# Attention scalars taken from rows before their norm, node rows stored partition first, the mean's scale moved into the subtraction

**Profile.** The page is one execution under the profiler, slowest core; times in us unless marked ns, Lnnn a source line. Parts: engine busy times, 40 slices in busy tenths (PEclk is TensorE's granted clock), DMA queues, the critical chain, the costliest instruction groups (busy, mean ns, idle before and its releaser), DMA issues. The chain is left out here.

```text
span 7661.1 us, 84930 instructions
## 1 busy us (share of the span) xinstructions
PE 4370.1 (57%) x18634; PEld 3348.9 (44%) x18635; DVE 3346.0 (44%) x10556; ACT 987.8 (13%) x2474; POOL 5051.4 (66%) x5585
## 2 busy tenths in 40 slices
PE   5765455555555559655555555553555555555555
PEld 3433344444333335433333333342555555555555
DVE  8894444455322223322222222223555555555555
ACT  4532000000000016100000000000111111111112
POOL 0004777777777750577777777773777777777772
PEclk8766555555555559655555555555555555555556
DMA  6324111111111149311111111116111111111112
GB/s 212 162 117 139 23 26 26 26 25 26 25 26 26 26 76 375 137 26 26 26 26 26 26 26 26 26 26 31 29 28 29 29 28 29 28 28 28 29 28 18
DMA packets 242317, 402.16 MB, mean 52 GB/s; under 512 B 134665, under 2 KB 136279, under 8 KB 216925
## 3 DMA queue, kind: packets, MB, share of 16 engines
q0 software_dynamic: 158720, 170.37, 13.3%
q1 hardware_dynamic: 82344, 225.26, 8.4%
q10 hardware_dynamic: 948, 3.44, 0.1%
HBM read 186.22 MB, written 212.51 MB: 52 GB/s over the span
## 5 line engine op out<-in xcount | busy, mean ns | idle before, releaser
L554 POOL DMA_INDIRECT ring<-message_table,idxr x3328 | 3229.6, 970 | 950.5 <-issue 786.6
L563 PE MATMUL ps<-ring,ohr 128*128 128x64 f32 x6656 | 2237.9, 444 | 1953.3 <-DMA ring<-message_table,idxr 1930.3
L563 PEld LDWEIGHTS ps<-ring,ohr 128*128 128x128 f32 x6656 | 1659.0, 312 | 2535.1 <-issue 2531.9
L576 DVE TENSOR_SCALAR ohr<-cst,arena 128x128 f32<-128x128 f32 x3328 | 891.2, 352 | 2946.7 <-PE ps L563 2946.4
L1507 POOL DMA_INDIRECT ring<-node_rows,wbuf x1632 | 1665.5, 1021 | 465.7 <-issue 396.2
L1453 PE MATMUL ps<-ring,ohr 128*128 x4032 | 925.2, 421 | 93.9 <-DVE ohr L1192 93.9
L1453 PEld LDWEIGHTS ps<-ring,ohr 128*128 128x128 f32 x4032 | 878.9, 330 | 163.0 <-issue 163.0
L1444 PE MATMUL ps<-identb,wbuf 128*16 128x128 bf16 x2016 | 257.2, 309 | 881.1 <-DVE wbuf L1184 881.1
L552 POOL TENSOR_TENSOR tick<-tick 1x1 f32<-1x1 f32 x416 | 76.1, 183 | 957.7 <-DMA message_table<-arena 950.6
L1220 DVE TENSOR_TENSOR arena<-arena,ps 128x65 f32 x2016 | 449.2, 223 | 521.5 <-issue 245.9
L538 ACT COPY idxr<-arena 128x8 int32<-128x8 int32 (+1 forms) x416 | 81.9, 197 | 4041.7 <-PE ps L563 4041.7
(11 more groups left out here) (221 smaller groups left out, 1776.9 us busy)
## 6 DMA issues: line engine op xcount, KB each, us to landing
message_table<-arena SPq DMA_DIRECT2D x74, 1056.0 KB, 4.0
message_table<-arena SPq DMA_DIRECT2D x74, 1024.0 KB, 3.9
ring<-message_table,idxr POOLq DMA_INDIRECT x3328, 2.4
ring<-node_rows,wbuf POOLq DMA_INDIRECT x1632, 2.5
message_table<-x2w SPq DMA_DIRECT2D x24, 1056.0 KB, 5.1
message_table<-ohr SPq DMA_DIRECT2D x24, 1024.0 KB, 5.3
wbuf<-in_L_gnn_W SPq DMA_DIRECT2D x4, 1040.0 KB, 10.2
node_rows<-x2w SPq DMA_DIRECT2D x1, 1788.5 KB, 24.0
```

The costliest lines, as they stand in the source:

```text
L554: nc.gpsimd.indirect_dma_start(payr[:, k, 0:D], None, table, bass.IndirectOffsetOnAxis(ap=idxr[:, k:k + 1], axis=0),).then_inc(slot[k], 16)
L563: ins = pe.matmul(ps[:, bass.ds(at[k - h * HALF] * D, D)], ohr[:, k, :], payr[:, k, 0:D], start=False, stop=False, skip_group_check=True)
L576: ins = nc.vector.tensor_scalar(ohr[:, k, :], iota, lo_f[:, bass.ds(i * U + k, 1)], norm[:, bass.ds(i * U + k, 1)], ALU.is_equal, ALU.mult)
```

**Starting point.**

| what | before |
|---|---|
| median of 3 runs (lowest, highest) | 7664.33 us (7658.7, 7666.49) |
| the profiled execution's own time, and its span | 7663.32 us, 7661.1 us |
| busy: PE, DVE, ACT, POOL | 57%, 44%, 13%, 66% of the span |
| granted TensorE clock, mean over the span | 0.544 |
| last message product of layer two, start | 5226.33 us |
| memset of the attention's sums on POOL (L1494) | 5227.13 to 5248.46 us |
| store of `source_parts` (294 KB), issue to landing | 28.0 us |
| load of `srcb` (294 KB), issued at 5328.55, to landing | 11.4 us |
| 16 residual loads of 96 KB each, issued over | 5328.93 to 5351.39 us |
| first gather of the attention loop | 5322.56 us |

**Reference program.**

```python
h = relu(segment_sum(x @ W1[type] of each edge's source, weighed) + x @ Wl1)
h = relu(segment_sum(h @ W2[type] of each edge's source, weighed) + h @ Wl2)
x = layernorm(x + h)                       # (x - mean) / sqrt(var + 1e-5), rows of 64

alpha_src = einsum('nhu,hu->nh', x @ W, a[:, :U, 0])     # 8 scalars a node
alpha_dst = einsum('nhu,hu->nh', x @ W, a[:, U:, 0])     # 8 scalars a node
att = exp(clip(leaky_relu(alpha_src[src] + alpha_dst[dst], 0.2), -2, 2))
att_norm = att / segment_sum(att, src)[src]
out = segment_sum((x @ W)[dst] * att_norm, src)
x = layernorm(x + leaky_relu(out.reshape(N, -1) @ merge, 0.2))
```

**Patch.** The attention's scalars are computed from the rows before their norm: a 64 x 64 centring matrix (the identity less 1/64) is multiplied into `wa` once, and the scalars are multiplied by each row's inverse deviation when they are copied out of PSUM. The layer's sum is made in two parts, of 24 and 25 blocks, and each part is announced to TensorE by itself. The scalars of blocks 0 to 31 and 32 to 48 lie in two PSUM banks and are copied out in two steps instead of 13. In HBM node `b * 128 + p` now has row `p * 49 + b`, in `node_rows` and in `source_parts`; the gather's destination indices are computed to match with three more instructions, and `srcb` is loaded by 8 DMAs instead of 1, the residual rows by 24 instead of 20. In both norms the mean's scale 1/64 is part of the subtraction.

```diff
         NA = len(GA)
+        HALVES = (range(0, 24), range(24, NB))
+        SCALED = (range(0, 32), range(32, NB))
+
+        def scalars(b, n):
+            return bank(2 if b < 32 else 7)[:, b % 32 * 2 * H:(b % 32 + n) * 2 * H]
         alphaT = [ohw[0:D, 512 * k:512 * k + 512] for k in range(2)]
...
-            sp.wait_ge(alpha_copied, NA)
-            sp.dma_start(node_rows.rearrange("(b p) f -> p b f", p=P), x2).then_inc(node_rows_stored, 16)
+            sp.wait_ge(alpha_copied, 2)
+            sp.dma_start(node_rows.rearrange("(p b) f -> p b f", b=NB), x2).then_inc(node_rows_stored, 16)
             sp.wait_ge(parts_ready, 1)
-            sp.dma_start(source_parts.rearrange("(b p) f -> p b f", p=P), asrcb).then_inc(parts_stored, 16)
+            sp.dma_start(source_parts.rearrange("(p b) f -> p b f", b=NB), asrcb).then_inc(parts_stored, 16)
             sp.wait_ge(parts_stored, 16)
-            sp.dma_start(srcb.rearrange("n (b f) -> n b f", f=HP), source_parts.rearrange("(b n) f -> n b f", n=WIN)).then_inc(parts_loaded, 16)
+            sv = source_parts.rearrange("(q n b) f -> q n b f", q=8, n=WIN)
+            for q in range(8):
+                sp.dma_start(srcb.rearrange("n (b q f) -> n q b f", q=8, f=HP)[:, q, :, :], sv[q]).then_inc(parts_loaded, 16)
             sp.wait_ge(residual_blank, 1)
-            rows = node_rows[0:(NG - 1) * 2 * P, :].rearrange("(g q r n) f -> q n g r f", q=8, r=2, n=WIN)
-            rest = node_rows[(NG - 1) * 2 * P:NB * P, :].rearrange("(q r n) f -> q n r f", r=2, n=WIN)
+            nv = node_rows.rearrange("(q r n b) f -> q r n b f", q=4, r=2, n=WIN)
             xv = x2w[:, 0:NG * 2 * D].rearrange("p (g r f) -> p g r f", r=2, f=D)
             for q in range(8):
                 for r in range(2):
-                    sp.dma_start(xv[q * WIN:q * WIN + WIN, 0:NG - 1, r, :], rows[q, :, :, r, 0:D]).then_inc(residual_loaded, 16)
+                    sp.dma_start(xv[q * WIN:q * WIN + WIN, 0:NG - 1, r, :], nv[q % 4, r, :, q // 4:2 * (NG - 1):2, 0:D]).then_inc(residual_loaded, 16)
             for q in range(4):
-                sp.dma_start(xv[q * WIN:q * WIN + WIN, NG - 1, :, :], rest[q, :, :, 0:D]).then_inc(residual_loaded, 16)
+                for r in range(2):
+                    sp.dma_start(xv[q * WIN:q * WIN + WIN, NG - 1, r, :], nv[q, r, :, NB - 1, 0:D]).then_inc(residual_loaded, 16)
...
             V.tensor_copy(wa[:, :], bank(7)[0:D, 4 * D:4 * D + 2 * H]).then_inc(merge_copied, 1)
+            dve.wait_ge(scalars_centred, 1)
+            V.tensor_copy(wa[:, :], bank(7)[0:D, 4 * D:4 * D + 2 * H]).then_inc(merge_copied, 1)
...
                 blocks_in(WEIGHTS - 1)
-                V.tensor_scalar(dst_word, type_words.bitcast(I32), (1 << SPLIT) - 1, None, ALU.bitwise_and).then_inc(source_parts_ready, 1)
+                link(V.tensor_scalar(dst_word, type_words.bitcast(I32), (1 << SPLIT) - 1, None, ALU.bitwise_and))
+                link(V.tensor_scalar(cols_x.bitcast(I32), dst_word, 7, None, ALU.arith_shift_right))
+                yield 2 * CB
+                link(V.tensor_scalar(dst_word, dst_word, P - 1, None, ALU.bitwise_and))
+                V.scalar_tensor_tensor(dst_word, dst_word, float(NB), cols_x.bitcast(I32), ALU.mult, ALU.add).then_inc(source_parts_ready, 1)
                 dve.wait_ge(source_parts_ready, 2)
...
             weighted_onehots(dve, 1)
-            layer_end(1)
+            for h in range(2):
+                dve.wait_ge(used[h], 2 * NJ)
             def normed(k, y, o, scratch, n):
                 link(V.tensor_reduce(stat[:, 0, 0:n], y, AX.X, ALU.add))
-                link(V.tensor_scalar(stat[:, 0, 0:n], stat[:, 0, 0:n], 1.0 / D, None, ALU.mult))
-                link(V.tensor_tensor(y, y, stat[:, 0, 0:n, None].to_broadcast([P, n, D]), ALU.subtract))
+                link(V.scalar_tensor_tensor(y, stat[:, 0, 0:n, None].to_broadcast([P, n, D]), -1.0 / D, y, ALU.mult, ALU.add))
                 link(V.tensor_tensor(scratch, y, y, ALU.mult))
...
-            link(V.scalar_tensor_tensor(xs, hs, 0.0, xs, ALU.max, ALU.add))
+            for blocks in HALVES:
+                part = slice(blocks[0], blocks[-1] + 1)
+                link(V.tensor_tensor(hs[:, part, :], ps[:, 0:NB * D].rearrange("p (b f) -> p b f", f=D)[:, part, :], hs[:, part, :], ALU.add))
+                V.scalar_tensor_tensor(xs[:, part, :], hs[:, part, :], 0.0, xs[:, part, :], ALU.max, ALU.add).then_inc(x1_ready, 1)
+            dve.wait_ge(x1_ready, 2)
+            y1 = ring[:, 0:NB * D].rearrange("p (b f) -> p b f", f=D)
+            link(V.tensor_reduce(stat[:, 0, 0:NB], xs, AX.X, ALU.add))
+            link(V.scalar_tensor_tensor(y1, stat[:, 0, 0:NB, None].to_broadcast([P, NB, D]), -1.0 / D, xs, ALU.mult, ALU.add))
+            link(V.tensor_tensor(hs, y1, y1, ALU.mult))
+            link(V.tensor_reduce(stat[:, 1, 0:NB], hs, AX.X, ALU.add))
+            V.tensor_scalar(stat[:, 1, 0:NB], stat[:, 1, 0:NB], 1.0 / D, EPS, ALU.mult, ALU.add).then_inc(variance_ready[0], 1)
             V.memset(x2[:, :, D:D + 1], 1.0)
-            normed(0, xs, x2[:, :, 0:D], ring[:, 0:NB * D].rearrange("p (b f) -> p b f", f=D), NB).then_inc(x1_ready, 1)
-            for g, blocks in enumerate(GA):
-                n = len(blocks)
-                z = bank(6 + g % 2, n * 2 * H).rearrange("p (b h) -> p b h", h=2 * H)
-                dve.wait_ge(alpha_product, g + 1)
-                V.tensor_copy(x2[:, blocks[0]:blocks[0] + n, D + 1:RW], z[:, :, H:2 * H])
-                V.tensor_copy(asrc[:, blocks[0]:blocks[0] + n, :], z[:, :, 0:H]).then_inc(alpha_copied, 1)
-
-
-            dve.wait_ge(alpha_copied, NA)
+            dve.wait_ge(deviation_ready[0], 1)
+            link(V.reciprocal(stat[:, 3, 0:NB], stat[:, 2, 0:NB]))
+            V.tensor_tensor(x2[:, :, 0:D], y1, stat[:, 3, 0:NB, None].to_broadcast([P, NB, D]), ALU.mult)
+            for k, blocks in enumerate(SCALED):
+                n, part = len(blocks), slice(blocks[0], blocks[-1] + 1)
+                z = scalars(blocks[0], n).rearrange("p (b h) -> p b h", h=2 * H)
+                scale = stat[:, 3, part, None].to_broadcast([P, n, H])
+                dve.wait_ge(alpha_product, len([1 for g in GA if g[0] <= blocks[-1]]))
+                V.tensor_tensor(x2[:, part, D + 1:RW], z[:, :, H:2 * H], scale, ALU.mult)
+                V.tensor_tensor(asrc[:, part, :], z[:, :, 0:H], scale, ALU.mult).then_inc(alpha_copied, 1)
+
+
+            dve.wait_ge(alpha_copied, 2)
             link(V.tensor_copy(asrcb[:, :, 0:H], asrc))
...
             load_indices(act, 1)
-            act.wait_ge(variance_ready[0], 1)
-            nc.scalar.activation(stat[:, 2, 0:NB], stat[:, 1, 0:NB], ACT.Sqrt).then_inc(deviation_ready[0], 1)
-
             for g, blocks in enumerate(GA):
+                if g == 6:
+                    act.wait_ge(variance_ready[0], 1)
+                    nc.scalar.activation(stat[:, 2, 0:NB], stat[:, 1, 0:NB], ACT.Sqrt).then_inc(deviation_ready[0], 1)
                 wait(act, alpha_product, g - 1)
                 act.wait_ge(alpha_rows_turned, g + 1)
-                nc.scalar.copy(alphaT[g % 2][:, 0:len(blocks) * P], bank(4 + g % 2, len(blocks) * P, D)).then_inc(alpha_rows_back, 1)
+                nc.scalar.copy(alphaT[g % 2][:, 0:len(blocks) * P], bank(g % 2, len(blocks) * P, D)).then_inc(alpha_rows_back, 1)
...
             ins.then_inc(merge_product, 1)
+            pe.wait_ge(merge_copied, 1)
+            pe.matmul(bank(7)[0:D, 4 * D:4 * D + 2 * H], centring[:, :], wa[:, :], start=True, stop=True).then_inc(scalars_centred, 1)
...
             sum_messages(pe, 1)
-            pe.wait_ge(merge_copied, 1)
-            pe.wait_ge(x1_ready, 1)
+            pe.wait_ge(merge_copied, 2)
             for g in range(NA + 1):
                 if g < NA:
                     wait(pe, alpha_rows_back, g - 1)
+                    pe.wait_ge(x1_ready, 1 if GA[g][-1] in HALVES[0] else 2)
                     for j, b in enumerate(GA[g]):
-                        ins = pe.transpose(bank(4 + g % 2, 512, D)[:, j * P:j * P + P], x2[:, b, 0:D], ident)
+                        ins = pe.transpose(bank(g % 2, 512, D)[:, j * P:j * P + P], xs[:, b, :], ident)
                     ins.then_inc(alpha_rows_turned, 1)
                 if g:
-
-                    wait(pe, alpha_copied, g - 2)
                     pe.wait_ge(alpha_rows_back, g)
-                    for j in range(len(GA[g - 1])):
-                        ins = pe.matmul(bank(6 + (g - 1) % 2)[:, j * 2 * H:(j + 1) * 2 * H], alphaT[(g - 1) % 2][:, j * P:j * P + P],
+                    for j, b in enumerate(GA[g - 1]):
+                        ins = pe.matmul(scalars(b, 1), alphaT[(g - 1) % 2][:, j * P:j * P + P],
                                         wa[:, :], start=True, stop=True)
                     ins.then_inc(alpha_product, 1)
-            pe.wait_ge(alpha_copied, NA)
-            pe.wait_ge(parts_loaded, 16)
+            pe.wait_ge(alpha_copied, 2)
```

(18 more changed lines are left out.)

**Predicted.** The prediction took single steps on idle engines before the attention's GpSimd gather loop as the bound; store 32.7 us earlier and 17 us more released SyncE's counting about 50 us sooner. Forecast 7614 us, 7604 to 7632 in 8 of 10 cases.

**After the run.** New time over old: 0.994, so faster.

| | before | after |
|---|---|---|
| median (lowest to highest) | 7661.93 us (7658.7 to 7666.49, 4 runs) | 7616.99 us (7614.27 to 7618.33, 4 runs) |
| ratio, 95% interval | | 0.994 (0.9923 to 0.9958) |
| span of the profiled execution | 7661.1 us | 7616.3 us |

A forecast was written before the change was run, and what follows sets the result against it.

The forecast's parts named there:

- That the end follows the loop's start, set by SyncE's count of landed tiles: Attention's gather loop: running it earlier moves the end equally; the seventeenth gather waited until 5354.55 for SyncE to issue all loads.
- The store of the node rows issued 32.7 us sooner: Before the attention: scalars need only half the sum and run beside the norm; store issued near 5265.5, the 11 us included.
- The mean's scale waiting for GpSimd's memset: Layer two's norm: the 11.01 us operation on 49 numbers per partition waits for the memset; folded into the subtraction, it is gone.
- About 7 us for the store in long runs: Store of the node rows: 1788.5 KB in long pieces takes about 7 us by size, instead of 24.0 in 292-byte pieces.
- the 17 us counted: Store of the node rows: the further saving from long pieces, 17 us.
- SyncE free at 5300 to 5306: SyncE's loads before the gather loop: begun near 5275.5, with 24 to 30 us of work, they then release the counting.
- the forecast's way to be slower: SyncE's now 32 loads cost some 3 us each; GpSimd stands until 5371, about 7681 us; slower by over 0.2%: chance 0.02.
- about 50 us sooner: SyncE's counting of landed tiles, which releases the seventeenth gather: at 5300 to 5306, about 50 us sooner than before.
- One for one to the end: Attention's loop of 1632 gathers, almost without a break to the end: whatever starts it sooner moves the end by the same amount.
- The centring and the new row numbers fall into slack: The added centring and new row numbers were claimed to fall into slack.
- The final norm, forecast 0.3 us shorter: The final norm was claimed to save 0.3 us.

**Why the prediction was right.**

**The main cause.** The attention loop could start sooner: counted from layer two's last sum, GpSimd's third batch of gathers, which SyncE releases once it has issued all its loads, starts at 70.7 us instead of 127.4, 56.7 us sooner, and the kernel became 44.9 us faster. With the early scalars and the folded scale alone that batch started 34.1 us sooner and the kernel took 7637.9 us; with the row layout alone it started 22.0 us sooner and the kernel took 7640.5 us (before: 7660.9). The two shares of the batch's start add to 56.1 of the 56.7, and those of the time, 23.0 and 20.4, to 43.3 of the 44.9.

**That the end follows the loop's start, set by SyncE's count of landed tiles: right in kind.** With 21 extra loads in front of SyncE's counting, and the first gathers where they were, the third batch started 18.8 us later than in the profile of the changed kernel from the same hours (20.8 against the first profile), and the kernel took 15.6 us longer. So SyncE's issuing of small loads lies on the path, although GpSimd's wait for it, 12 us, looked small in the profile before.

**The store of the node rows issued 32.7 us sooner: right, 32.4.** The scalars no longer wait for the norm. TensorE needs 34.4 us from its first transposition to its last product (5233.64 to 5268.0), and the norm, about 25.6 us (5229.94 to 5255.55), runs beside it.

**The mean's scale waiting for GpSimd's memset: right.** Starting the memset after the norm, with VectorE's instructions untouched, took that operation from 11.01 to 0.19 us and the kernel from 7660.9 to 7649.4. Folding it away alone gave 10.6 us at the store and 7647.6 us. The Trainium skill, on the page "SBUF — State Buffer" (section "SBUF: two separate sides"), says that VectorE in a two-port mode and GpSimd lock each other out of a shared pair of ports for a whole instruction; this trace agrees, since the wait ended with the memset, though no run here shows in which mode the operation ran. In the changed kernel VectorE waits 10.26 us for TensorE at the end of the scalars, but the norm is not free to grow by as much: ScalarE takes the root, for which it waited 2.63 us, before the copy that TensorE's seventh group of products needs, and these products waited for that copy (0.39 us). A variance some 10 us later would presumably hold TensorE back too, so the fold and the overlap would belong together; that is argued from the trace and was not run.

**About 7 us for the store in long runs: right in kind, a little long.** The prediction scaled a store of long pieces by size; 1788.5 KB land in 5.7 us instead of 24.0. The layout brought more than the 17 us counted, 22.0 to 22.6 at the third batch: the store of the source scalars fell from 28.0 to 4.1 us, and SyncE issued it in 0.32 us instead of 11.4, no longer stuck behind the queue of short pieces. The Trainium skill's page "DMA: Bandwidth & Descriptors" (section "Specifications") puts the least transfer for full rate at 512 bytes and says that shorter ones are read, modified and written; the trace agrees that 292 byte pieces are slow, but no run here separates that mechanism from the mere count of pieces.

**SyncE free at 5300 to 5306: right.** Its eight loads, sixteen and eight took from 5275.10 to 5300.01, 24.9 us, and 26.9 us in a second profile; the 21 loads before took 25.4 us (5328.55 to 5353.90). So by these profiles the eleven more cost 1.5 us at most, and a load about 0.8 us, not the 3 us that the forecast's way to be slower supposed. SyncE's queue in the kernel before:

```profile
5300.54 11.37 SPq L664 DMA_DIRECT2D source_parts<-ohr  x1
5328.55 0.34 SPq L666 DMA_DIRECT2D xh<-source_parts  x1
...
5351.43 2.47 SPq L675 DMA_DIRECT2D x2w<-node_rows  x4
```

The forecast "about 50 us sooner" was 6.7 us short at this point, counted from the last sum.

**One for one to the end: the step that failed.** The prediction held that whatever starts the loop sooner moves the end as much. In the profiles 56.7 us arrived as 44.8. From the third batch on the loop took 2315.7 us instead of 2306.6 (2316.9 in a second profile of the same kernel), which is 9.1 us; the other 2.8 us are no work of the loop, since that execution reached layer two's last sum later (5229.94 instead of 5227.12), within the scatter. The prediction had the batch 6.7 us too little and these 11.9 us at nothing; that the misses partly cancel, and 7617 came so close to the 7614 forecast, is in part luck.

Most of the longer loop's time can be found in the gathers. One step of the loop, timeline from 5712 to 5716, first of the changed kernel, then of the kernel before:

```profile
5712.33 0.94 POOL L1537 DMA_INDIRECT ring<-node_rows,wbuf  x1 [0.30 <-issue]
...
5713.06 1.22 DVE L1222 TENSOR_TENSOR ohr<-wbuf 128x1024 f32<-128x1024 bf16 x1
...
5713.57 1.52 POOL L1537 DMA_INDIRECT ring<-node_rows,wbuf  x1 [0.30 <-issue]
...
5715.40 0.94 POOL L1537 DMA_INDIRECT ring<-node_rows,wbuf  x1 [0.30 <-issue]
```

```profile
5712.44 1.22 DVE L1192 TENSOR_TENSOR ohr<-wbuf 128x1024 f32<-128x1024 bf16 x1
...
5712.59 1.88 POOL L1507 DMA_INDIRECT ring<-node_rows,wbuf  x1 [0.30 <-issue]
```

A gather that begins while VectorE multiplies the windows by the weights (1.22 us, 252 times) ends about 0.8 us after that product does (5715.09 and 5714.28 in the changed kernel) instead of 0.94 us after its own start. Counted over the timelines, 207 of the 1632 gathers took over 1.1 us before and 211 after, every one of them begun during such a product; what they took above 0.95 us sums to 118 us before, 127 after and 131 in the second profile. From the third batch to the last gather's end the loop grew by 11.3 us (2173.1 to 2184.4), so the held gathers are most of it. Over the eight profiles the two go together: 114.7 to 121.7 us held with 2169.7 to 2177.0 us of loop in the five without both parts, 125.5 to 131.1 with 2183.4 to 2185.7 in the three with both. Their number hardly changed; more of them began early in the product's run. The product began more than 1.0 us after the start of the latest gather 25 times of 252 before, and 40, 41 and 43 times in the three profiles with both parts of the change; in the four experiments without both it was 22 to 25. The new row order is not to blame by itself, since with the layout alone the loop took 2306.5 us. Why the two engines shift against each other is open, and so is which part does it: with the early scalars and the folded scale alone the loop took only 3.2 us longer in its one profile, but by the medians that kernel became only 23.0 us faster where its third batch came 34.1 us sooner. That taking the product away shortens the gathers was not tried.

**The centring and the new row numbers fall into slack: nothing speaks against it.** Both run before layer one's last sum, which starts at 2834.39 us, before at 2835.40; a second profile of the changed kernel has 2840.01, so a cost of a few microseconds would not show. The final norm, forecast 0.3 us shorter, takes 25.64 us with the residual's sum instead of 25.86.

**What to carry to other kernels.**

When a loop bound by one engine fills the rest of the kernel, find what releases its first blocked step, not its first step: here a queue that had to issue small loads before it could count. Move work that needs only unscaled data in front of the norm, and look at what ran beside any tiny operation with an odd duration, since scheduling the neighbour elsewhere can cure it without touching the operation. Store in the order of the partitions when every reader can compute its index, and check afterwards whether the loop's own pace has stayed the same.

**What the runs showed of the hardware that was not expected.**

- An indirect gather of 128 rows, 0.94 us by itself, took up to 2 us, before the change and after, when it began during a VectorE product of 1.22 us, and ended some 0.8 us after it. Both inputs of that product lie in SBUF, and the gather takes its indices from there. The Trainium skill, page "SBUF — State Buffer" (section "SBUF: two separate sides"), names VectorE operations with two SBUF inputs as a holder of the shared ports against GpSimd operations that read SBUF; the trace agrees, without a run that undoes it.
- The memset, which reads nothing, did not slow the long two-input operations of the norm: the square takes 3.42 us during the memset (5244.03 in the changed kernel) and 3.42 us without it (5247.01 with the memset moved). Of VectorE's operations in the norm, only those that scale 49 numbers took longer beside it: 11.01 us for the mean's scale before the change, 0.38 us for the variance's after it, against 0.19 alone.
- A DMA whose queue holds thousands of short pieces blocks the issuer of the next one: SyncE's issue of the source scalars took 11.0 us behind the store of the node rows in 6272 pieces and 0.32 us behind the same store in 128. Its own pieces changed with it, from 6272 to 128, but the node rows' 6272, with nothing ahead of them, were issued in 0.38 us.
